# Two attentions and a mixture of experts on one core: scores from two float32r halves in two row tiles, the causal mask taken in VectorE's maximum, masked probabilities cleared by GpSimd, loops written out

## The chip, the core and the metric

The kernel runs on one core of a Trainium2 chip. Five engines work beside each other, each through its own queue of instructions in order, and wait for each other by semaphores: TensorE (PE; PEld are its weight loads), VectorE (DVE), ScalarE (ACT), GpSimd (POOL) and SyncE (SP), which issues most of the DMAs. The metric is the device time of one execution in microseconds (us), as the median of several runs; smaller is better.

## The reference

The input x has 2 batches of 1024 tokens with 128 features. It is normalised (`xn`), and three things are added:

```python
xn = _layernorm(x)
x = x + attn(xn) + ffn(xn)
# attn: 16 heads of 8 columns, q and k brought to length 1, no mask
q, k = _l2norm(q), _l2norm(k)
scores = g_scale * einsum('bhqd,bhkd->bhqk', q, k)
out = softmax(scores) @ v
# ffn: rmsnorm, rotary q and k, 4 key heads repeated for 16 query heads, causal mask
scores = where(causal, einsum(q, k) / sqrt(8), -inf)
x = x + softmax(scores) @ v @ wo
# then a top-2 mixture of 4 experts, hidden size 384
x = x + moe(rmsnorm(x))
```

The first attention is called *cos* below and the second *causal*.

## The kernel before

**Front.** Four chunks of 512 tokens are normalised, transposed and projected to q, k and v. A float32 value of q or k is then written as three bf16 parts (high, middle, low) and the high one again: 4 parts of 8 columns a head (`PARTS`, DVE lines L686 to L692, ACT lines L516 to L522, POOL line L432).

**Iterations.** An iteration is one batch and one group of four heads, so there are 8. It has 32 cos steps and 22 causal steps. A step is one filling of a *slot*, two of PSUM's eight banks (there are two slots, used in turn): PE writes scores of one tile of 128 keys against up to 1024 queries (`scores`, L1027), keys on the partitions. A product of q and k takes 72 rows of parts (`TERMS`), a bias row stands at row 96, and the matmul goes over all 128 rows. ACT turns the slot into probabilities with one exp of up to 1024 columns (L540), into one of the two buffers of `probs`. PE multiplies the probabilities with the values (`values`, L1041): half a tile is 512 queries of four heads in four column tiles of 32, in float32, with a column of ones that gives the sum of a row. The sums stay in two banks (`acc`).

**Jobs.** The last two banks (`aux`) are filled and emptied in turn by *jobs*, which PE fills (`aux_job`) and DVE empties (`empty_slot`, `normalise`): the transposes of q and k of the next iteration (L986, emptied at L705), the causal scores once more with queries on the partitions, of which DVE takes the row maximum (L994, with the mask added by a matmul, L999; reduced at L711), the transpose of the negated maxima (`neg_max`), and the transposes of the finished sums (L1005, L721, L723). SP lays the transposed parts out as rows with DMAs (`lay_out`, L319). The exp needs the maximum subtracted, so the maxima go through SP as two more rows of the causal queries.

**Mask.** In the causal steps DVE clears the probabilities above the diagonal (`zero_masked`, L733); for the last two key tiles the mask is added on PE (L1030).

**Order.** All queues are written by hand. A table (`COS_ISSUED`, `CAUSAL_JOB_STEPS`) says at which step a job is issued, and the products with the values of a tile follow the scores of the next one. PE's loop `Fori` has two iterations in its body and runs four times. POOL copies the next values into their padded buffers (L442, L449) and adds the cos result to x (L455).

**Tail.** After the last iteration: the projection of the causal attention, the gate, and the experts chunk by chunk.

Of the kernel before, what the change touches and what calls it, by code (L numbers as in the profile page):

```python
# [5 lines left out]
F32 = mybir.dt.float32  # L39
BF16 = mybir.dt.bfloat16  # L40
# [9 lines left out]
CT = 4  # L50
# [24 lines left out]
COS_STEPS = [(j, h, 1) for j in range(SEQ_TILES) for h in range(GROUP)]  # L75
CAUSAL_STEPS = ([(j, h, 1) for j in range(4) for h in range(GROUP)]
                + [(j, h, 2) for j in (4, 5) for h in (0, 2)] + [(6, 0, 4), (7, 0, 4)])
STEPS = len(COS_STEPS) + len(CAUSAL_STEPS)
ZEROED_TILES = 6
ZEROED_STEPS = sum(j < ZEROED_TILES for j, h, heads in CAUSAL_STEPS)  # L80
ROWS_CLEARED = 6
TURN = 3 * GROUP

PIECES = [(t, p, min((t + 1) * P - p * BANK, BANK)) for t in range(SEQ_TILES) for p in range(1 + t // 4)]
PACKED = {P: 4, 2 * P: 2, 3 * P: 1, 4 * P: 1}
MAXIMA = [[(t, p, w, h, PACKED[w]) for t, p, w in PIECES for h in range(pair, pair + 2, PACKED[w]) if PACKED[w] < 4]
          for pair in (0, 2)]
ALL_HEADS = [(t, p, w, 0, GROUP) for t, p, w in PIECES if PACKED[w] == GROUP]
FIRST_PAIR = [("max", 0, piece) for piece in ALL_HEADS + MAXIMA[0]]
EARLY = 4
COS_JOBS = FIRST_PAIR[EARLY:]  # L100
COS_JOBS.insert(1, ("out_causal", 1, 0))

COS_JOBS[7:7] = [("key", 0, 0), ("query", 0, 0)]
COS_JOBS += [("max", 1, piece) for piece in MAXIMA[1][:2]] + [("neg_max", 0, 0)]
COS_JOBS += [("max", 1, piece) for piece in MAXIMA[1][2:]] + [("cos", 0, 0), ("neg_max", 1, 0)]
CAUSAL_JOBS = [("cos", 1, 0), ("out_cos", 0, 0), ("out_cos", 1, 0)] + FIRST_PAIR[:EARLY] + [("out_causal", 0, 0)]

MAX_STEPS = 29
COS_ISSUED = ([0, 0] + [-(-(len(COS_JOBS) - 1) * (i + 1) // MAX_STEPS) for i in range(MAX_STEPS)]  # L110
              + [len(COS_JOBS)])
CAUSAL_JOB_STEPS = (0, 5, 6, 9, 11, 14, 16, 20)
CAUSAL_ISSUED = [sum(step <= i for step in CAUSAL_JOB_STEPS) for i in range(len(CAUSAL_STEPS))]
# [26 lines left out]

# [1146 lines left out]
```

## Time and profile before

| | |
|---|---|
| median of three runs | 784.09 us (784.05 to 785.6) |
| span of the profiled execution, first to last instruction | 780.7 us |
| PE busy | 691.8 us (89%) |
| ACT busy | 469.6 us (60%) |
| DVE busy | 442.5 us (57%) |
| POOL busy | 81.5 us (10%) |

The span is 3.4 us less than the median; that much lies around the first and the last instruction. Busy times are averages over the front (some 90 us), the iterations (to some 622 us) and the tail. A float32 product with the values is two records in the trace for one instruction of the kernel (1024 records for 512), a bf16 product one.

### The profile page before, as it was taken

Reading aid. Unit: us, or ns where it says so; the run is one execution under the profiler, and the core shown is the slowest. Engines: PE = TensorE matmul, PEld = TensorE weight load, DVE = VectorE, ACT = ScalarE, POOL = GpSimd, SP = SyncE. Lnnn points to the kernel's source line nnn. Section 1 sums busy time; section 2 is a strip of 40 time slices with the busy share of each in tenths; the row PEclk is TensorE's granted clock in tenths of the full one; section 3 lists DMA queues with packets and bytes.
Section 4 is the critical chain, followed back from the end, with each engine's and each line's share of the span. In section 5 each row is a group of like instructions: output and inputs, shape, how many; then the busy total and the mean of one; then the engine's idle time right before and its main releaser. Section 6 shows DMA issues by size and latency. Waiting matters only on the chain.

```text
span 780.7 us, 14508 instructions
## 1 busy us (share of the span) xinstructions
PE 691.8 (89%) x4525; PEld 299.1 (38%) x4590; DVE 442.5 (57%) x915; ACT 469.6 (60%) x547; POOL 81.5 (10%) x194
## 2 busy tenths in 40 slices
PE   0634399999989999998999999899999978999997
PEld 0323233333333333333333334333333444656564
DVE  7687566556556646655655665465566445333343
ACT  0254477777767777776777777677777742222221
POOL 9444400100100010010000001001000020000000
PEclk9976599999999999999999999999999999999999
DMA  6002110200101011020111102001010100000000
GB/s 197 1 0 59 41 39 5 60 21 19 46 18 39 17 46 36 4 61 11 33 29 34 39 11 53 18 23 42 21 40 21 41 1 1 1 13 14 0 13 13
DMA packets 22222, 23.05 MB, mean 30 GB/s; under 512 B 6452, under 2 KB 13748, under 8 KB 22172
## 3 DMA queue, kind: packets, MB, share of 16 engines
q1 hardware_dynamic: 21308, 22.01, 11.4%
q8 instruction: 41, 0.67, 0.4%
q10 hardware_dynamic: 864, 0.30, 0.2%
q14 instruction: 9, 0.07, 0.0%
HBM read 3.84 MB, written 1.05 MB: 6 GB/s over the span
## 4 chain that ended last, share of the span: by engine, by line
PE 81%; DVE 5%; issue 5%; SPq 3%; ACT 3%; DMA 1%; DVEq 1%; POOL 0%; ACTq 0%; POOLq 0%
PE ps L1041 24%; PE ps L1027 22%; PE ps L994 9%; PE ps L1239 6%; PE ps L1203 5%; PE ps L1204 5%; SPq L319 3%; PE ps L986 2%; PE ps L1005 2%; PE ps L999 2%; ACT probs L540 1%; PE ps L965 1%; DMA x_tok<-in_x 1%; PE ps L1209 1%; PE ps L1175 1%
## 5 line engine op out<-in xcount | busy, mean ns | idle before, releaser
L540 ACT ACTIVATE probs<-ps 128x1024 f32<-128x1024 f32 (+4 forms) x432 | 392.5, 958 | 142.6 <-PE ps L1027 117.7
L711 DVE TENSOR_REDUCE neg_piece<-ps 128x1 f32<-128x512 f32 (+3 forms) x308 | 200.5, 662 | 91.3 <-PE ps L999 49.5
L1027 PE MATMUL ps<-q_cos_t,k_cos_t 128*128 128x512 bf16 x471 | 144.8, 384 | 22.6 <-DMA q_causal_t<-parts_t_query 18.7
L1041 PE MATMUL ps<-probs,v_cos_pad 128*32 128x512 f32 x1024 | 136.6, 604 | 0.0
L994 PE MATMUL ps<-k_causal_t,q_causal_t 96*128 96x512 bf16 (+3 forms) x395 | 121.4, 330 | 12.3 <-issue 8.9
L1027 PE MATMUL ps<-q_causal_t,k_causal_t 128*128 128x512 bf16 (+3 forms) x364 | 85.5, 326 | 1.4
L588 ACT ACTIVATE probs<-ps 128x512 f32<-128x512 f32 x48 | 28.6, 597 | 93.3 <-PE ps L1204 93.2
L733 DVE TENSOR_TENSOR probs<-probs,keep 128x128 f32<-128x128 f32 (+1 forms) x160 | 51.7, 323 | 56.4 <-ACT probs L540 55.3
L1041 PE MATMUL ps<-probs,v_causal_pad 128*32 128x512 f32 (+3 forms) x768 | 81.8, 498 | 0.6
L994 PEld LDWEIGHTS ps<-k_causal_t,q_causal_t 96*128 96x128 bf16 x395 | 38.6, 98 | 95.9 <-DVE neg_piece L711 56.5
L1027 PEld LDWEIGHTS ps<-q_cos_t,k_cos_t 128*128 128x128 bf16 x516 | 42.6, 99 | 82.5 <-ACT probs L540 34.7
L937 DVE TENSOR_TENSOR probs<-probs,ps 128x512 f32<-128x512 f32 x48 | 33.0, 687 | 69.6 <-ACT probs L588 69.5
L1027 PEld LDWEIGHTS ps<-q_causal_t,k_causal_t 128*128 128x128 bf16 x384 | 28.2, 97 | 86.6 <-ACT probs L540 71.8
L1203 PE MATMUL ps<-probs,w 128*128 (+1 forms) x98 | 51.9, 612 | 2.4 <-DVE probs L937 2.3
L999 PE MATMUL ps<-mask_q,ident_b 128*128 128x128 bf16 x267 | 52.7, 225 | 0.0
L1204 PE MATMUL ps<-probs,w 128*128 (+1 forms) x98 | 51.0, 602 | 0.0
L1239 PEld LDWEIGHTS ps<-w,probs 128*128 128x128 f32 x384 | 44.4, 192 | 9.4 <-issue 9.3
L455 POOL TENSOR_TENSOR x_tok<-x_tok,att_cos 128x256 f32 x8 | 5.8, 728 | 390.9 <-DVE att_cos L723 390.9
L1239 PE MATMUL ps<-w,probs 128*128 128x128 f32 x384 | 45.9, 276 | 0.2 <-DVE probs L937 0.2
L1041 PEld LDWEIGHTS ps<-probs,v_cos_pad 128*32 128x32 f32 x1024 | 20.4, 108 | 33.8 <-issue 33.2
L742 DVE COPY out_t<-ps 128x512 f32<-128x512 f32 x32 | 21.9, 685 | 18.3 <-PE ps L1041 18.3
L999 PEld LDWEIGHTS ps<-mask_q,ident_b 128*128 128x128 bf16 x267 | 26.8, 100 | 13.9 <-issue 0.3
(144 smaller groups left out, 501.3 us busy)
## 6 DMA issues: line engine op xcount, KB each, us to landing
q_cos_t<-parts_t_q_cos SPq DMA_DIRECT2D x108, 48.0 KB
k_cos_t<-parts_t_k_cos SPq DMA_DIRECT2D x108, 48.0 KB
q_causal_t<-parts_t_query SPq DMA_DIRECT2D x108, 48.0 KB
w<-in_w SPq DMA_DIRECT2D x3, 768.0 KB, 7.2
k_causal_t<-parts_t_key SPq DMA_DIRECT2D x27, 48.0 KB
x_tok<-in_x SPq DMA_DIRECT2D x4, 256.0 KB, 4.3
out_dram<-x_tok SPq DMA_DIRECT2D x4, 256.0 KB, 2.3
q_causal_t<-neg_max_t SPq DMA_DIRECT2D x16, 8.0 KB
```

Of the source, the lines that this page charges most:

```text
L540: act.activation(probs[:, j % 2, h:h + heads, start:SEQ], step_view(n, j, heads, causal), ACT.Exp).then_inc(probs_ready, 1)
L588: act.activation(gated[k % 2], ps[:, k % 2, :], ACT.Silu).then_inc(experts_done["silus"], 1)
L711: dve.tensor_reduce(neg_piece[:, h:h + heads, t, piece], aux[k][:, 0:heads * width].rearrange("p (h n) -> p h n", h=heads), AX.X, ALU.max, ...
L733: dve.tensor_tensor(diagonal, diagonal, keep[:, :].unsqueeze(1).to_broadcast([P, heads, P]), ALU.min).then_inc(masked_probs_zeroed, 1)
L937: dve.tensor_tensor(hidden[e % 2][:, h, :], gated[k % 2], ps[:, 2 + k % 2, :], ALU.mult)\
L994: ins = pe.matmul(aux[k][:, i * width:(i + 1) * width], q_causal_t[parity][0:BIAS_ROW, h + i, t * P:(t + 1) * P], k_causal_t[parity][0:BIA ...
L999: ins = pe.matmul(aux[k][:, (i + 1) * width - P:(i + 1) * width], ident_b[:, :], mask_q[:, :], start=False, stop=True, skip_group_check=True)
L1027: ins = pe.matmul(s[:, at:at + n_cols], keys, queries[:, q0:q0 + n_cols], start=first, stop=True, skip_group_check=True)
L1041: ins = pe.matmul(acc[32 * h:32 * h + 32, half, at:at + hi - lo], v, probs[:, j % 2, h, lo:hi], start=(j == 0 and at == 0), stop=True, ski ...
L1203: pe.matmul(ps[:, k % 2, :], w_1[:, e, h * P:(h + 1) * P], tokens, start=True, stop=True)
L1204: pe.matmul(ps[:, 2 + k % 2, :], w_3[:, e, h * P:(h + 1) * P], tokens, start=True, stop=True)\
L1239: ins = pe.matmul(ps[:, 4 + e % 2, t * DIM:(t + 1) * DIM], hidden[e % 2][:, h, t * P:(t + 1) * P], w_2[:, e * HT + h, :], start=h == 0, st ...
```

## The change

- **Two halves.** q and k are written as two float32r halves instead of four bf16 parts: ACT rounds the first, DVE subtracts for the second. A product of q and k takes 32 rows, the shift of the maximum two more (`SCORE_ROWS`, 35). The halves stay 4 bytes wide.
- **Two heads at once.** Heads 0 and 2 lie on partitions 0 to 34 and heads 1 and 3 on 64 to 98, so two matmuls of a step are in two row tiles of 64 rows and write two different banks. A step is now two heads by up to 512 queries, or four heads where 256 or fewer are left: 32 cos steps, 20 causal steps.
- **Maximum.** The mask matmul is gone. Where a piece has a diagonal, DVE adds the mask and takes the minimum of the negated scores in one `tensor_tensor_reduce`; otherwise the old reduction stays. Fourteen of the 36 fillings are made for the next iteration, in its predecessor's causal stage (before: 4).
- **Zeroing.** POOL's `affine_select` clears the triangle of all four heads of a tile (8 an iteration), and copies values between the second and the third of them.
- **Order.** The `Fori` loops are gone, jobs are placed by `jobs_of`. The product with the values of a half follows its last step by two steps, or by three where it holds a diagonal.
- **Lay-out.** 20 DMAs for cos (24 before), 14 for rope (15), 4 for the maxima (2), with rows of 4 KB instead of 2 KB; q and k buffers are doubled for cos. The expert weights are loaded later, over the buffers of the halves.

```diff
-PARTS = 4
+HALVES = 2
+HALF_COLS = HALVES * HD
+PRODUCT_ROWS = 4 * HD
+MAX_ROWS = PRODUCT_ROWS + 1
+SHIFT_ROW = PRODUCT_ROWS + 1
+SCORE_ROWS = SHIFT_ROW + 2
+HEAD_ROWS = 64
...
+COS_STEPS = [(j, pair, half * BANK, BANK) for j in range(SEQ_TILES) for half in range(2) for pair in PAIRS]
...
+EARLY = 14
...
+            def lay_out_key(signal, to, base, of, first):
+                copy_rows(signal, to, base, of, first, HALF_COLS)
+                copy_rows(signal, to, base + HALF_COLS, of, first + HD, HD)
+                copy_rows(signal, to, base + HALF_COLS + HD, of, first, HD)
...
+                    triangle = probs[:, j % 2, :, j * P:(j + 1) * P]
+                    pool.affine_select(out=triangle, in_=triangle, compare_op=ALU.is_ge, fill=0.0, base=0,
+                                       pattern=[[0, GROUP], [1, P]], channel_multiplier=-1).then_inc(masked_zeroed, 1)
...
+                if q0 == max(0, kind * j * P) and heads[0] == 0 and tile >= 2:
+
+                    old_it, old = divmod(tile - 2, 2 * SEQ_TILES)
+                    act.wait_ge(value_units_done, old_it * UNITS_AN_ITERATION
+                                + units_through(old // SEQ_TILES, old % SEQ_TILES))
...
+                        if on_diagonal:
+                            ins = dve.tensor_tensor_reduce(
+                                out=masked_scores[:, k, at:at + keys], in0=scores, in1=mask_q[:, BANK - keys:BANK],
+                                scale=-1.0, scalar=BIG, op0=ALU.add, op1=ALU.min, accum_out=to)
+                        else:
+                            ins = dve.tensor_reduce(to, scores, AX.X, ALU.max, negate=True)
...
+                if n >= 2:
+                    pe.wait_ge(probs_ready, n - 1)
+                for h in heads:
+                    i, a = h % 2, h // 2
+                    rows = slice(i * HEAD_ROWS, i * HEAD_ROWS + SCORE_ROWS)
...
+                    ins = pe.matmul(slot(n)[:, i, at:at + width], rounded(keys[:, j * P:(j + 1) * P]),
+                                    rounded(queries[:, q0:q0 + width]), start=True, stop=True, skip_group_check=True)
...
+                    lag = 3 if kind == CAUSAL and half == j // CT else 2
+                    if units // UNITS_AN_ITERATION * STEPS + last_step + lag > n:
+                        break
+                    value_unit(units)
```

In PE's queue, cos stage, before: the scores of two steps (L1027, two halves of one head) with jobs of maxima between them (L994), then half a tile of products with the values (L1041). REGISTER_ALU rows compute the loop's counts.

```order
L1027 MATMUL ps<-q_cos_t,k_cos_t 128x512 x2
L975 REGISTER_ALU
L994 MATMUL ps<-k_causal_t,q_causal_t 128x512
L1124 REGISTER_ALU
L1128 REGISTER_ALU
L1041 MATMUL ps<-probs,v_cos_pad 32x512 x4
L1059 REGISTER_ALU
```

And now, at the same place (L988 are the scores, two heads; L960 the maxima; L1008 the values):

```order
L988 MATMUL ps<-q_cos_t,k_cos_t 128x512 x2
L960 MATMUL ps<-k_causal_t,q_causal_t 128x128
L960 MATMUL ps<-k_causal_t,q_causal_t 128x384
L988 MATMUL ps<-q_cos_t,k_cos_t 128x512 x2
L960 MATMUL ps<-k_causal_t,q_causal_t 128x512 x2
L1008 MATMUL ps<-probs,v_cos_pad 32x512 x4
```

The order is the same; the register rows and the mask rows (L999) are gone, and one filling can hold two pieces.

In PE's queue, end of an iteration, before: the products with the values of the causal tiles 6 (256 columns) and 7 (128), with the next iteration's first scores.

```order
L1030 MATMUL ps<-mask_k,ident_b 128x128
L1122 REGISTER_ALU
L1041 MATMUL ps<-probs,v_causal_pad 32x256 x4
L1054 ISA
L1027 MATMUL ps<-q_cos_t,k_cos_t 128x512 x2
L1059 REGISTER_ALU
L1027 MATMUL ps<-q_cos_t,k_cos_t 128x512 x2
L1041 MATMUL ps<-probs,v_causal_pad 32x128 x4
```

And now, from step 50 on (scores of tile 6 first; L968 are the transposes of a finished half):

```order
L988 MATMUL ps<-q_causal_t,k_causal_t 128x256 x4
L960 MATMUL ps<-k_causal_t,q_causal_t 128x512
L968 MATMUL ps<-ident,out_t 128x128 x4
L1008 MATMUL ps<-probs,v_causal_pad 32x512 x4
L988 MATMUL ps<-q_causal_t,k_causal_t 128x128 x4
L988 MATMUL ps<-q_cos_t,k_cos_t 128x512 x2
L1008 MATMUL ps<-probs,v_causal_pad 32x384 x4
L988 MATMUL ps<-q_cos_t,k_cos_t 128x512 x2
L1008 MATMUL ps<-probs,v_causal_pad 32x256 x4
L988 MATMUL ps<-q_cos_t,k_cos_t 128x512 x2
L1008 MATMUL ps<-probs,v_causal_pad 32x128 x4
```

The products with the values of tiles 4 to 7 (512, 384, 256, 128 columns) each stand one step later against the scores than before, behind scores that lie up to three steps ahead.

In DVE's queue, a piece of maxima before:

```order
L699 REGISTER_ALU
L711 TENSOR_REDUCE neg_piece<-ps 128x1
L699 REGISTER_ALU
L711 TENSOR_REDUCE neg_piece<-ps 128x1
L699 REGISTER_ALU
```

And now, two pieces with a diagonal (the second row of each reads the accumulated minimum):

```order
L696 ISA masked_scores,neg_piece<-ps,mask_q 128x128
L696 ISA neg_piece 128x1
L696 ISA masked_scores,neg_piece<-ps,mask_q 128x384
L696 ISA neg_piece 128x1
L696 ISA masked_scores,neg_piece<-ps,mask_q 128x128
```

A masked maximum is two instructions of DVE; 32 of an iteration's 48 pieces have a diagonal.

## Rows read from the trace of the kernel before

**Rows 1.** The page: span, and busy time of each engine.

```profile
span 780.7 us, 14508 instructions
PE 691.8 (89%) x4525; PEld 299.1 (38%) x4590; DVE 442.5 (57%) x915; ACT 469.6 (60%) x547; POOL 81.5 (10%) x194
```

**Rows 2.** Busy times in one iteration's length; start:end, length, engines, granted clock, DMA.

```profile
300.00:366.20 66.20, 62.48 (x459) 23.09 (x461) 38.58 (x82) 48.06 (x54) 3.14 (x17) 1.00 0.13 31
```

**Rows 3.** The chain that ended last, at two ends of PE's loop: start, us.

```profile
225.20 2.46 issue
...
357.57 2.40 issue
```

**Rows 4.** The same chain, PE's pieces around one iteration's end: start, us until the next.

```profile
215.36 1.00 PE ps L1041 x8
216.36 0.54 PE ps L1027 x2
...
217.12 0.36 PE ps L1041 x8
...
221.53 0.44 PE ps L1005 x4
...
228.05 0.43 PE ps L1027 x2
```

**Rows 5.** Groups of PE by shape, 300 to 440 us: busy us, mean ns of one.

```profile
L1027 PE MATMUL ps<-q_cos_t,k_cos_t 128*128 128x512 bf16 x128 | 38.8, 379 | 1.0 <-issue 0.3 <-ACT probs L540 0.3
...
L999 PE MATMUL ps<-mask_q,ident_b 128*128 128x128 bf16 x68 | 13.3, 220 | 0.0
...
L1005 PE MATMUL ps<-ident,out_t 128*128 128x128 f32 x32 | 4.9, 275 | 0.1
...
L986 PE MATMUL ps<-ident_b,parts_rope 128*128 128x128 bf16 x40 | 3.3, 221 | 0.0
```

**Rows 6.** The exps by shape, 300 to 440 us, and two in a row from the timeline.

```profile
L540 ACT ACTIVATE probs<-ps 128x1024 f32<-128x1024 f32 x84 | 81.7, 1021 | 29.4 <-PE ps L1027 26.9 <-remote 1.2 <-PE ps L1030 1.2
...
L540 ACT ACTIVATE probs<-ps 128x768 f32<-128x768 f32 x12 | 9.1, 808 | 2.8 <-PE ps L1027 2.8
...
304.42 1.94 ACT L540 ACTIVATE probs<-ps 128x1024 f32<-128x1024 f32 x2 [0.80 <-PE ps L1027]
```

**Rows 7.** DVE's groups by shape, 300 to 440 us.

```profile
L711 DVE TENSOR_REDUCE neg_piece<-ps 128x1 f32<-128x512 f32 x51 | 34.5, 690 | 12.0 <-PE ps L994 9.9 <-PE ps L999 1.7
...
L733 DVE TENSOR_TENSOR probs<-probs,keep 128x128 f32<-128x128 f32 x32 | 9.5, 297 | 11.2 <-ACT probs L540 10.9
...
L742 DVE COPY out_t<-ps 128x512 f32<-128x512 f32 x8 | 5.5, 685 | 4.6 <-PE ps L1041 4.6
...
L794 DVE CAST neg_max_parts<-neg_max 128x16 bf16<-128x16 f32 x4 | 0.7, 175 | 0.1
```

**Rows 8.** POOL: one select of 128 columns (timeline), the copies of values (300 to 440 us).

```profile
1.80 0.29 POOL L377 TENSOR_SCALAR_AFFINE_SELECT ident<-ident 128x128 f32<-128x128 f32 x1 [0.23 <-POOL keep L374]
...
L442 POOL COPY v_cos_pad<-v_cos 128x32 f32 x16 | 2.7, 222 | 0.1
```

**Rows 9.** SP: twelve lay-out DMAs in a row (timeline); issue to landing (the DMA view).

```profile
303.02 9.05 SPq L319 DMA_DIRECT2D q_causal_t<-parts_t_query  x12
...
q_cos_t<-cos_shift SPq DMA_DIRECT2D x1, 8.0 KB, 2.2
```

**Rows 10.** The front and the first exps, timeline: start, us.

```profile
29.68 1.02 ACT L494 ACTIVATE probs<-ps 128x1024 f32<-128x1024 f32 x1 [6.58 <-PE ps L969]
...
39.32 1.23 DVE L686 TENSOR_TENSOR probs<-probs,parts_cos 128x1024 f32<-128x1024 f32 x1 [0.31 <-ACT parts_cos L516]
...
43.91 1.02 ACT L494 ACTIVATE probs<-ps 128x1024 f32<-128x1024 f32 x1 [1.35 <-DVE parts_rope L692]
...
80.23 9.04 SPq L319 DMA_DIRECT2D q_causal_t<-parts_t_query  x12
...
88.33 1.94 ACT L540 ACTIVATE probs<-ps 128x1024 f32<-128x1024 f32 x2 [1.28 <-PE ps L1027]
```

**Rows 11.** The last exp, timeline.

```profile
621.57 0.60 ACT L540 ACTIVATE probs<-ps 128x512 f32<-128x512 f32 x1 [0.75 <-PE ps L1030]
```

More of the change, by code:

```diff
@@ L94 @@
[L94 to L113, printed above, removed]
@@ new lines @@
+STEPS = len(COS_STEPS) + len(CAUSAL_STEPS)
+COS, CAUSAL = 0, 1
+ALL_STEPS = [(COS, *step) for step in COS_STEPS] + [(CAUSAL, *step) for step in CAUSAL_STEPS]
+UNITS = []
+for _n, (_kind, _j, _heads, _q0, _width) in enumerate(ALL_STEPS):
+    _half = _q0 // BANK
+    if UNITS and UNITS[-1][:3] == (_kind, _j, _half):
+        UNITS[-1] = (_kind, _j, _half, _n)
+    else:
+        UNITS.append((_kind, _j, _half, _n))
+UNITS_AN_ITERATION = len(UNITS)
+COS_UNITS = sum(u[0] == COS for u in UNITS)
+MASKS = SEQ_TILES
@@ new lines, with jobs_of @@
+PAIR_FILLS = len(MAXIMA) // 2
+EARLY = 14
+FIRST_JOBS = [("cos", 0, 0), ("cos", 0, 1), ("rope", 0, 0), ("rope", 0, 1)] + [(k, 0, h, f) for k, h, f in MAXIMA[:EARLY]]
+def jobs_of(it):
+    last = it == ITERS - 1
+    cos = [("out_causal", it - 1, 1)] if it else []
+    if not last:
+        cos += [("rope", it + 1, 0), ("rope", it + 1, 1)]
+    cos += [(k, it, h, f) for k, h, f in MAXIMA[EARLY:PAIR_FILLS]] + [("neg_max", it, 0)]
+    cos += [(k, it, h, f) for k, h, f in MAXIMA[PAIR_FILLS:]] + [("neg_max", it, 1)]
+    steps = 26
+    out = [(5 + n * (steps - 5) // len(cos), job) for n, job in enumerate(cos)]
+    if not last:
+        out += [(27, ("cos", it + 1, 0)), (29, ("cos", it + 1, 1))]
+    out += [(34, ("out_cos", it, 0)), (36, ("out_cos", it, 1))]
+    if not last:
+        out += [(37 + n, (k, it + 1, h, f)) for n, (k, h, f) in enumerate(MAXIMA[:EARLY])]
+    out += [(50, ("out_causal", it, 0))]
+    return sorted(out, key=lambda x: x[0])
@@ L131, in build, with last_max @@
+JOBS = [(0, job) for job in FIRST_JOBS]
+for _it in range(ITERS):
+    JOBS += [(_it * STEPS + step, job) for step, job in jobs_of(_it)]
+JOBS += [(ITERS * STEPS + 4, ("out_causal", ITERS - 1, 1))]
+JOB_OF = {job: n for n, (step, job) in enumerate(JOBS)}
+N_FIRST = len(FIRST_JOBS)
+def last_max(it, pair):
+    kind, head, fill = MAXIMA[(pair + 1) * PAIR_FILLS - 1]
+    return JOB_OF[(kind, it, head, fill)]
+LAID = {"cos": 16 * 5 * GROUP, "rope": 16 * (2 * GROUP + 6), "neg_max": 16 * 2}
 def build(nc, x, wq_cos, wk_cos, wv_cos, g_scale, g1, g2, wq, wk, wv, wo, gate, w1, w2, w3,
@@ L524, in _ @@
+                act.wait_ge(rope_steps, 4 * c + 4)
+                act.activation(rounded(rope_parts[:, :, 0, :]), rope_a.rearrange("p (h d) -> p h d", d=HD), ACT.Copy)\
+                   .then_inc(first_halves, 1)
             copy_xt(0)
             save_xn(0)
[L526 to L541 removed]
@@ L727, in zero_masked @@
[L727 to L742 removed]
+                    fill, at = JOBS[n][1][3], 0
```

955 lines of the change are left out of this document (436 added, 519 removed).

## The prediction

> **What bounds the kernel now.** First the page's busy times: PE works 691.8 of 780.7 us, the others 60% or less [rows 1]. The profiled execution ends 3.4 us under the median of the runs (780.7 against 784.09), so I sum against the span and add 3.4. Then the chain that ended last: its two waits named "issue", of 2.46 and 2.40 us at 225.20 and 357.57 [rows 3], are the ends of PE's loop, two iterations apart. So an iteration lasts (357.57 - 225.20) / 2 = 66.2 us. In such a length PE is busy 62.5, ACT 48.1, DVE 38.6 and POOL 3.1, at a granted clock of 1.00, that is 2.4 GHz [rows 2]. The chain inside an iteration is PE's own pieces one behind another. PE bounds the eight iterations, and each us taken from PE counts until another queue is longer or PE has to wait.
>
> **PE's rates.** Two 512-column bf16 scores take 0.43 us, and 0.54 behind values [rows 4]: one column a cycle, 0.215 for 512, and 0.11 for the change out of the four column tiles. Four products with values take 1.00 for 512 columns and 0.36 for 128 [rows 4], so about 0.15 + 0.85 x w / 512; with the 0.11 a half tile is 1.11. A transpose of 128 float32 columns is 0.44 / 4 = 0.11 [rows 4]. A bf16 one is about 0.055 by the column rate. Records overlap, so their means (0.379 for 512 columns) are no step times [rows 5].
>
> **PE's sum, before and after, per iteration.**
> - Cos scores: 64 x 0.215 = 13.8. After: 32 pairs. If two row tiles run beside each other at one column a cycle, a pair is 0.215 + 0.02 for the second one's start: 7.5.
> - Causal scores: 18,432 columns are 7.7, mask 0.4. After: half, with starts 4.3.
> - Maxima: 18,432 columns 7.7 and 32 masks x 0.055 = 9.4. After: the same columns one after another, the masks gone, 8.4.
> - Values: 16 x 1.11 + 10.7 for the causal ones = 28.4, unchanged.
> - Transposes: 36 bf16 and 16 float32 ones, two small ones: 4.0. After: 32 float32 ones, two small: 3.7.
> - Changes of tiling: 10 transposing jobs an iteration now stand between row-tiled products, two changes each. The nearest rows are the 0.11 and 0.15 around values [rows 4], so 20 x 0.1 = 2.0; bounds 0 and 3.0.
>
> Before: 63.7, or 64.7 once 1.5 of the 66.2 go to the loop's end and its refilling (half of 2.4, and 0.3). After: 54.3.
>
> By the Trainium skill ("TensorEngine Tiling (Array Packing)", section "Key Properties") a change of tiling mode drains TensorE. That speaks against this change; the trace agrees around values [rows 4], and a full drain at each of the 20 changes is the upper bound above.
>
> **The other engines after.** ACT: an exp of 1024 columns is 1.94 / 2 = 0.97 [rows 6]. The 512-column exp, 0.60 [rows 11], and the step from 768 to 1024 columns (0.808 to 1.021 [rows 6]) give some 0.12 a call, so 32 x 0.97 + 17.7 = 48.8. DVE: 0.690 for 512 columns, 0.297 for 128 [rows 7], so 1.02 ns a column and 0.17 a piece; 48 pieces are 26.8. The masked maximum has no row. Its floor is the plain reduction of the same piece. Its ceiling is twice the rate per column. I take the floor, since the copy from PSUM, which also writes 512 elements, takes 0.685, as long as the reduction [rows 7]. Its second instruction, the read of the accumulated value, lies between 0.1 and the smallest row, 0.175 [rows 7]; I take 0.175, and 32 make 5.6. With copies (8.2), normalising (2.2) and the shift (1.4) DVE has 44 an iteration. The 8 clearings of 128 columns of four heads leave DVE (16 x 0.297 = 4.8) and go to POOL: 512 elements between 0.61 (0.29 [rows 8] and the column step of ACT) and 1.16 (4 x 0.29); I take 0.8, 6.4 an iteration, on an engine busy 3.1 of 66.
>
> **Where PE waits, by stages of an iteration.** No queue sum reaches 54.3, but slots and jobs tie the queues together.
> - Steps 0 to 4: few jobs, ACT sets the pace, 5 x 0.97 = 4.9.
> - Steps 5 to 26: PE 22 x 0.235 + 11 x 1.11 + 22 fillings 5.1 + 22 transposes and tilings 2.5 = 25.0. Each pair's last filling must be reduced (0.69 and a read), then three small DVE steps (3 x 0.18) come before PE's transpose of the shift, behind which scores and values queue: 1.2 twice. Where five second fillings share a step, DVE keeps a bank 0.3 too long. 28.7.
> - Steps 27 to 31: ACT again, 5.2.
> - Steps 32 to 51: PE 20.2. POOL's first clearings and its copies of values (0.222 each [rows 8]) keep tiles 1 and 2 some 0.5. At the end (the order rows of PE from step 50 on) the values of tiles 4 to 7 stand three steps behind, so the exp of step 50 waits for a product that stands behind score 50, a filling and four transposes; score 52 waits for that exp, the next exp for the next product, and so on. Exp (0.3 to 0.97) and product (0.36 to 1.0) alternate instead of overlapping for four steps: about 3. 24 in all.
> - Accumulator reads that no wait hides: 0.9.
>
> Sum 63.7 against 66.2: 2.5 gained an iteration, although PE's work shrinks by 10. PE idles for DVE and for the end of the iteration.
>
> **Front, first iteration, end.** A chunk of the front lasts 43.91 - 29.68 = 14.2 [rows 10], held together by DVE's and ACT's part-making, where an operation on 1024 columns takes 1.02 to 1.23; two of the six steps go, some 2.5 a chunk, 10 in all (bounds 4 and 10). First exp at 78 instead of 88.3 [rows 10]. But iteration 0 now has nothing made ahead: 14 DMAs for rope at 9.05 / 12 = 0.755 [rows 9] are 10.6 and the landing 2.2, which end at about 91 while cos runs on. Then 14 fillings with 20 pieces, 16 of them masked, stand after step 1 in PE's queue, ahead of all further scores: 7168 columns x 1.02 ns + 20 x 0.17 + 16 x 0.175 = 13.4 on DVE. Iteration 0 is some 24 longer than the others: 88. Iterations 1 to 6: 6 x 63.7 = 382. The last, with no jobs for a next one: 58. The last exp then ends at 78 + 88 + 382 + 58 = 606, against 621.57 + 0.60 [rows 11]: 16 earlier. Tail: the same work; one us more for the last transposes ahead of it, one less without loops. Span 765, **768 us** with 3.4.
>
> **Rivals.**
> 1. *Row tiles do not overlap.* No row of before has two row tiles. Then cos scores are again 13.8 and causal 7.7: PE 64, less what fills today's waits: 7 more an iteration, 768 + 54 = **822**, slower. It turns to a loss once more than 2 of the 10 us of overlap are missing.
> 2. *A 4-byte operand streams at two cycles a column.* The float32 transposes take 0.11, the bf16 scores per 128 columns 0.055 [rows 4], and the records of a float32 transpose, a mask and a bf16 transpose of 128 columns (275, 220, 221 ns) stand 0.055 apart too [rows 5]; that speaks for it. Scores and maxima gain 20 on PE, 13 of it over the waits: 768 + 8 x 12.6 = **869**.
> 3. *The masked maximum runs at half rate.* 16 us more on DVE in an iteration, about 7 past what PE waits anyway: **825**. The copy's full speed out of PSUM [rows 7] speaks against it.
> 4. *The waits dissolve.* The products at the end and the shift don't hold PE: 54.3 and 3 of waits, 768 - 7 x 6.5 = **722**.
>
> On rival 2 the Trainium skill ("FP8 and Floating Point Precision", section "TensorE Precision Notes") says that true FP32 takes four passes, and that a reduced FP32 reads 4 bytes and truncates. The full float32 products with values, 0.85 for four of 512 columns in four tiles, and two records each [rows 4], agree with several passes; no run here shows the reduced one.
>
> **Chances.** Forecast 0.60 (748 to 788, from the bounds: reads 0.1, tiling 0 or 3.0, front 4, POOL 0.61 or 1.16); rival 1 0.12, rival 2 0.09, rival 3 0.10, rival 4 0.09. The range 728 to 826 leaves out rival 2, rival 4's fast half and a little more. A measurement tells about 0.2% from no change. The forecast's upper end reaches 784 with some 0.05 of its chance, 0.03 of it within 0.2%. Faster 0.64, same 0.03, slower 0.33.
>
> **What would show it.** Right: an iteration of 63 to 64; PE busy about 54 in it, with waits of some 3 at its end and 1 at each shift; pairs of scores 0.235 apart; masked maxima of 512 at 0.69; iteration 0 near 88; last exp at 606. Wrong: pairs at 0.43 (rival 1) or 0.86 (rival 2), masked maxima at 1.2 (rival 3), a last wait of PE for POOL, or a granted clock under 1.00 in the iterations, since PE rests more than before.

## The result: slower, 834.8 us, and TensorE's clock with it

The changed kernel takes 834.8 us in the median of four executions (823.5 to 844.4), against 784.1, which is 1.065 times as long. By the two fast executions among the four (823.5 and 832.3) the ratio is 1.054, 95% interval 1.047 to 1.061. The forecast was 768 us in a range of 728 to 826, and faster. The four executions lie far apart, and in step with TensorE's mean granted clock: 823.5 us at 0.906, 832.3 at 0.895, 837.4 at 0.884, 844.4 at 0.872; the trace of before has 0.966. The trace is that of the 837.4 us. It answers to [rows 1]; the last line is PE's granted clock in 40 slices of the span, in tenths.

```profile
span 835.6 us, 10927 instructions
PE 701.7 (84%) x4076; PEld 306.0 (37%) x4076; DVE 388.3 (46%) x1074; ACT 456.0 (55%) x520; POOL 117.6 (14%) x253
...
PEclk9875565899998996998999999899955599999999
```

In before the same line has low values in the front alone:

```profile
PEclk9976599999999999999999999999999999999999
```

DVE lost 54 us of work and PE 450 instructions, as the change says, and yet PE is busy 10 us longer: its instructions last longer. A table of stretches shows where (start:end, length, busy time of PE, PEld, DVE, ACT and POOL, granted clock, DMA). The first line is a rest before the first maxima, the second a part of iteration 0, the third iteration 1, the fourth most of iteration 7.

```profile
76.50:86.00 9.50, 0.00 (x0) 0.00 (x0) 0.00 (x0) 0.98 (x2) 0.00 (x0) 0.50 0.53 83
109.00:153.00 44.00, 41.77 (x169) 14.20 (x165) 14.63 (x47) 20.08 (x21) 0.00 (x0) 0.50 0.09 14
180.56:248.91 68.35, 60.26 (x418) 23.41 (x418) 33.86 (x104) 48.62 (x52) 7.92 (x26) 0.98 0.18 28
608.00:661.00 53.00, 50.95 (x209) 16.15 (x201) 15.64 (x50) 26.85 (x28) 0.63 (x1) 0.50 0.00 1
```

For 44 us of iteration 0 and 53 us of iteration 7 PE is busy nearly all the time and works at 1.2 GHz; in iterations 1 to 6 there are five shorter falls, of 3 to 14 us. The timeline shows what PE did before the fall at 109 us. It waited 1.41 us for DVE's third small step of the shift; its next products with values (L1008) take 1.76 us to the next instruction instead of 1.00.

```profile
107.79 0.18 DVE L725 TENSOR_TENSOR neg_max<-neg_piece 128x16 f32<-128x16 f32 x1
108.00 0.17 DVE L731 CAST neg_max_parts<-neg_max 128x16 fp32r<-128x16 f32 x1
108.21 0.17 DVE L733 TENSOR_TENSOR neg_max_parts<-neg_max,neg_max_parts 128x16 fp32r<-128x16 f32 x1
...
108.44 0.33 PE L956 MATMUL ps<-ident,neg_max_parts 128*128 128x128 f32 x1 [1.41 <-DVE neg_max_parts L733]
...
108.70 1.84 PE L1008 MATMUL ps<-probs,v_cos_pad 128*32 128x512 f32 x8
...
110.47 0.80 PE L988 MATMUL ps<-q_cos_t,k_cos_t 35*128 35x512 f32 x2
```

One iteration of this trace (the same view), from 460.06 to 526.91, ran at full clock throughout. Its stages are those of the prediction: steps 0 to 4, 5 to 26, 27 to 31, 32 to 51, and the whole.

```profile
460.06:465.05 4.99, 3.85 (x31) 1.80 (x32) 0.73 (x2) 4.74 (x6) 0.21 (x1) 1.00 0.00 0
465.05:495.10 30.05, 26.67 (x178) 9.99 (x179) 18.51 (x57) 21.25 (x24) 0.00 (x0) 1.00 0.18 28
495.10:500.60 5.50, 5.26 (x38) 1.67 (x30) 1.83 (x3) 4.83 (x7) 0.00 (x0) 1.00 0.12 20
500.60:526.91 26.31, 22.91 (x178) 9.54 (x178) 12.77 (x45) 17.82 (x22) 7.74 (x25) 1.00 0.23 37
460.06:526.91 66.85, 58.69 (x418) 22.99 (x418) 33.84 (x104) 48.64 (x53) 7.95 (x26) 1.00 0.18 29
```

So there are two losses: even at full clock an iteration is 66.85 us, not 63.7, which is 25 us in eight iterations, and much of the kernel isn't at full clock, which is most of the other 46 of the 71 us between the forecast span and this one.

### The profile page after: what moved, and what is told of

Its sections match the earlier page's. It is cut to its first block, busy times and chain, and to the rows that moved or that the text cites. A ratio compares the mean times of both kernels' runs of the same rounds, so it can differ in the third digit from the quotient of the medians.

```text
span 835.6 us, 10927 instructions
## 1 busy us (share of the span) xinstructions
PE 701.7 (84%) x4076; PEld 306.0 (37%) x4076; DVE 388.3 (46%) x1074; ACT 456.0 (55%) x520; POOL 117.6 (14%) x253
## 4 chain that ended last, share of the span: by engine, by line
PE 73%; DVE 12%; ACT 10%; issue 2%; SPq 1%; DMA 1%; DVEq 0%; ACTq 0%
PE ps L1008 27%; PE ps L988 17%; ACT probs L552 8%; PE ps L960 8%; PE ps L1096 5%; PE ps L1082 4%; PE ps L1083 4%; PE ps L954 2%; DVE masked_scores L696 2%; DVE neg_piece L700 2%; PE ps L968 2%; SPq L318 1%; PE ps L923 1%; DMA x_tok<-in_x 1%; PE ps L956 1%
## 5 line engine op out<-in xcount | busy, mean ns | idle before, releaser
L552 ACT ACTIVATE probs<-ps 128x1024 f32<-128x1024 f32 (+2 forms) x416 | 389.9, 990 | 214.2 <-PE ps L988 179.7
L988 PE MATMUL ps<-q_cos_t,k_cos_t 35*128 35x512 f32 x512 | 137.8, 533 | 33.3 <-ACT probs L552 19.1
L1008 PE MATMUL ps<-probs,v_cos_pad 128*32 128x512 f32 x1024 | 164.4, 719 | 0.0
L696 DVE CUSTOM_DVE_ANT_0 masked_scores<-ps,mask_q 128x128 bf16<-128x128 f32 (+3 forms) x256 | 113.6, 488 | 88.8 <-PE ps L960 87.9
L960 PE MATMUL ps<-k_causal_t,q_causal_t 33*128 33x512 f32 (+3 forms) x384 | 114.2, 397 | 27.4 <-DMA q_causal_t<-parts_t_rope 10.4
L988 PEld LDWEIGHTS ps<-q_cos_t,k_cos_t 35*128 35x128 f32 x512 | 60.2, 215 | 174.1 <-ACT probs L552 120.6
L700 DVE TENSOR_REDUCE neg_piece<-ps 128x1 f32<-128x512 f32 x128 | 84.9, 688 | 48.8 <-PE ps L960 48.8
L988 PE MATMUL ps<-q_causal_t,k_causal_t 35*128 35x512 f32 (+3 forms) x384 | 77.5, 419 | 15.3 <-ACT probs L552 14.3
L960 PEld LDWEIGHTS ps<-k_causal_t,q_causal_t 33*128 33x128 f32 x384 | 68.5, 209 | 51.0 <-DVE neg_piece L696 24.2
L1008 PE MATMUL ps<-probs,v_causal_pad 128*32 128x512 f32 (+3 forms) x768 | 85.4, 518 | 0.9 <-ACT probs L552 0.8
L988 PEld LDWEIGHTS ps<-q_causal_t,k_causal_t 35*128 35x128 f32 x384 | 38.0, 190 | 96.3 <-ACT probs L552 72.8
L1082 PE MATMUL ps<-probs,parts_cos 128*128 128x512 f32 x96 | 49.6, 599 | 2.2 <-DVE probs L901 1.9
L1083 PE MATMUL ps<-probs,parts_cos 128*128 128x512 f32 x96 | 49.1, 593 | 0.0
L1096 PE MATMUL ps<-parts_rope,probs 128*128 128x128 f32 x384 | 45.7, 276 | 1.5 <-DVE probs L901 1.4
L1008 PEld LDWEIGHTS ps<-probs,v_cos_pad 128*32 128x32 f32 x1024 | 21.6, 116 | 36.9 <-issue 28.7
```

Of the source, the lines that this page charges most:

```text
L552: act.activation(step_probs(n), step_scores(n), ACT.Exp).then_inc(probs_ready, 1)
L696: ins = dve.tensor_tensor_reduce(out=masked_scores[:, k, at:at + keys], in0=scores, in1=mask_q[:, BANK - keys:BANK], scale=-1.0, scalar=BI ...
L700: ins = dve.tensor_reduce(to, scores, AX.X, ALU.max, negate=True)
L960: ins = pe.matmul(aux[k][:, at:at + keys], rounded(q_causal_t[it % 2][rows, a // 2, t * P:(t + 1) * P]), rounded(k_causal_t[it % 2][rows, ...
L988: ins = pe.matmul(slot(n)[:, i, at:at + width], rounded(keys[:, j * P:(j + 1) * P]), rounded(queries[:, q0:q0 + width]), start=True, stop= ...
L1008: ins = pe.matmul(acc[32 * h:32 * h + 32, half, at:at + hi - lo], v, probs[:, j % 2, h, lo:hi], start=j == 0, stop=True, skip_group_check= ...
```

## The experiments

Two theories on the clock stood at the start. **Rests:** PE waits more than before, and its waits bring the clock down. **Rows:** a score now goes over 35 rows of the array and a maximum over 33 (before: 128 and 96), and that is why the clock is low. A third said that the waits themselves cost the time and the clock only goes along.

**1. The loops alone.** The kernel before, with every loop written out and nothing else.

```diff
-            with sp.Fori(0, ITERS // 2) as pair:
+            for pair in range(0, ITERS // 2):
```

> The kernel before with its loops written out and nothing else. The prediction put the loop's ends at 2.4 us in every second iteration and some 0.3 of refilling: 8 x 1.3 to 1.5 us less, 772 to 774 us, at the clock of before. If a loop's end hides other work that PE must do anyway, 778 to 784.

Measured: 770.5 us, ratio 0.980 (0.975 to 0.984). An iteration is 64.6 us, with PE busy 64.4 of it. The loop's price was read nearly rightly from [rows 3]. All of what the other edits bring must be measured against 770.5, not 784.

**2. 64 rows in the scores.** Rows 35 to 63 of q are zero, so the result is the same.

```diff
-                    rows = slice(i * HEAD_ROWS, i * HEAD_ROWS + SCORE_ROWS)
+                    rows = slice(i * HEAD_ROWS, (i + 1) * HEAD_ROWS)
```

> The changed kernel; each score product goes over all 64 rows of its row tile instead of 35 (the added rows of q are zero). Columns, order and waits are the same. If the low clock comes from PE's rests alone (clock theory), nothing moves: 823 to 845 us, mean clock 0.87 to 0.91. If it matters how many rows of the array a product uses (width theory), the stretches at half clock in the first and the last iteration get shorter and the time falls under 815 us.

Measured: 797.1 us (795.7 to 798.6), mean clock 0.946. Nothing but the number of rows differs, and 38 us are gone by the medians, 26 if the fastest execution of the changed kernel is taken. Iteration 0 falls from 105.0 to 87.3 us (88 had been forecast), iteration 7 from 82 to 62. PE waits for the first shift of iteration 0 as in the changed kernel (1.42 us, up to 107.60), and the clock stays at 1.00 behind it. It still falls around each iteration's end, for 3 to 7 us, but it comes back. So rests alone don't explain the long stretches, and rows have a part in them.

**3. Products in the rests.** Full float32 products, read by nobody, before the first maxima and before four score steps around an iteration's end.

```diff
+            def warm(job, width, times):
+                pe.wait_ge(aux_read, job + 1)
+                for _ in range(times):
+                    pe.matmul(aux[job % 2][:, 0:width], ident[:, :], mask_q[:, 0:width], start=True, stop=True,
+                              skip_group_check=True)
...
+                    if n >= STEPS - 2 and n % STEPS in (STEPS - 2, STEPS - 1, 0, 1):
+                        warm(job, 256, 1)
...
+                    warm(4, BANK, 5)
```

> The changed kernel with products added that nobody reads: five full float32 ones of 512 columns before the first maxima, where PE rests 10 us, and one of 256 columns before each of the four score steps around an iteration's end, where PE rests 0.5 to 1.1 us four times. Clock theory (the rests lower the clock, and the half clock costs some 60 us): mean clock over 0.95, 775 to 795 us although PE does 4 x 0.43 us more an iteration. Rival (the order of the waits costs the time and the clock is a bystander): 835 to 850 us.

Measured: 850.6 us, mean clock 0.90 in its trace. By the expectations that is the rival's number. But the experiment was weaker than meant: a rest of 1.14 us was left at an iteration's end, and those at the shift stayed.

```profile
320.43 0.64 PE L1008 MATMUL ps<-probs,v_causal_pad 128*32 128x256 f32 x8
322.22 0.49 PE L988 MATMUL ps<-q_cos_t,k_cos_t 35*128 35x512 f32 x2 [1.14 <-ACT probs L552]
```

It tells only that more work in some of the rests doesn't hold the clock.

**4. The end of an iteration in another order.** The products with the values of causal tiles 4 to 7 come two steps behind the scores, and four transposes move from step 50 to step 5 of the next iteration.

```diff
-                    lag = 3 if kind == CAUSAL and half == j // CT else 2
+                    lag = 3 if kind == CAUSAL and half == j // CT and j < CT else 2
...
-    cos = [("out_causal", it - 1, 1)] if it else []
+    cos = [("out_causal", it - 1, 0), ("out_causal", it - 1, 1)] if it else []
...
-    out += [(50, ("out_causal", it, 0))]
```

> The changed kernel with two moves in the order: the products with the values of the causal tiles 4 to 7 come two steps behind their scores instead of three, and the transposes of the finished causal half 0 go from step 50 to step 5 of the next iteration. At full clock an iteration of 66.8 us should lose the 3 us of rests at its end: 63 to 64. Clock theory: with the rests gone the five short falls of the clock after an iteration's end go too, some 20 us more; 785 to 800 us in all, since the first and the last iteration keep theirs. Order theory without the clock: 8 x 3 = 24 less, 800 to 812 us, falls as before. If the rests only move: 830 or more.

Measured: 871.1 us (863.4 to 873.2), clock 0.82: none of the three. The long rests at the end are gone, and the clock now falls in the middle of the cos steps of iterations 0 to 6, for 34 to 41 us. This is iteration 2, up to the fall, at half clock, and after it:

```profile
257.71:275.75 18.04, 15.35 (x108) 6.33 (x110) 7.31 (x19) 12.23 (x14) 1.81 (x3) 0.99 0.20 31
275.75:309.68 33.93, 31.35 (x122) 10.42 (x122) 13.16 (x41) 15.48 (x16) 0.00 (x0) 0.50 0.05 9
309.68:336.21 26.53, 25.01 (x194) 10.15 (x194) 13.54 (x44) 21.07 (x24) 6.14 (x23) 1.00 0.26 40
```

In PE's timeline the rest ahead of the fall is the wait for the shift again. The products with values at 276.51 run at half clock: four records take 1.08 us there, and eight take 1.07 at 274.12.

```profile
273.38 0.33 PE L955 MATMUL ps<-ident,neg_max_parts 128*128 128x128 f32 x1 [1.18 <-DVE neg_max_parts L732]
273.64 0.55 PE L959 MATMUL ps<-k_causal_t,q_causal_t 33*128 33x128 f32 x2
274.12 1.07 PE L1007 MATMUL ps<-probs,v_cos_pad 128*32 128x512 f32 x8
...
276.51 1.08 PE L1007 MATMUL ps<-probs,v_cos_pad 128*32 128x512 f32 x4
```

An iteration has two shifts, one for each pair of heads, and this one is the first. The changed kernel comes to its first shift without a wait in iterations 1 to 6, and waits for the second alone:

```profile
472.41 0.33 PE L956 MATMUL ps<-ident,neg_max_parts 128*128 128x128 f32 x1
...
492.35 0.33 PE L956 MATMUL ps<-ident,neg_max_parts 128*128 128x128 f32 x1 [1.18 <-DVE neg_max_parts L733]
```

Only in its iterations 0 and 7 does it wait for the first shift (1.41 us up to 108.44, 1.00 up to 606.86), and these are the two with the long half clock, which starts within 0.5 us of the wait's end. The order of run 4, with one more job ahead of the first shift, has a wait of 1.2 us there in iterations 1 to 6 too, and half clock 2 us behind each. So run 4 took rests from the end of an iteration and brought a new one into its cos steps. It isn't a rule without exception: in iteration 7 of run 4 PE waits 1.41 us for the first shift and the clock stays at 1.00.

**5 and 6. Wide rows in the maxima too, alone and with the new end.** The shift goes to rows 62 and 63, so a maximum goes over 62 rows and a score over 64.

```diff
-MAX_ROWS = PRODUCT_ROWS + 1
-SHIFT_ROW = PRODUCT_ROWS + 1
+MAX_ROWS = 62
+SHIFT_ROW = 62
```

> The changed kernel with the two shift rows moved from rows 33 and 34 to 62 and 63, so that scores go over 64 rows and maxima over 62; rows between are zero in q. The run with 64 rows in the scores alone took 797.1 us (64 of 128 rows' worth, maxima still 33). Width theory: the falls of 3 to 6 us that were left in each iteration go or shrink: 785 to 795 us. If the rests alone cause those falls: 795 to 799, falls as they were.

> The same with the order at an iteration's end changed (products with the values of causal tiles 4 to 7 two steps behind, the transposes of causal half 0 moved to step 5). Its effect at full clock, which could not be seen before, since the clock was at half for 34 of 78 us of an iteration: 3 us an iteration, 24 in all, so 761 to 771 us. If the clock falls again as it did with 35 and 33 rows: 850 or more. If the rests only move into the next steps: 785 to 795.

Measured: 795.4 us for the rows alone, as with 64 rows in the scores, so the maxima's rows add nothing that shows. With the new end 778.7 us, ratio 0.990 (0.987 to 0.993). Runs 4 and 6 have one order and differ by zero rows alone: 871.1 and 778.7 us. In run 6 both waits of 1.2 us for the shift are there in iterations 1 to 6, and from 101 us on the clock stays at 1.00 up to the last exp, but for 3 us in iteration 7. An iteration:

```profile
360.02:425.64 65.62, 58.16 (x422) 23.21 (x418) 33.91 (x104) 48.73 (x53) 7.94 (x25) 1.00 0.30 65
```

But the new end was to give 3 us an iteration, and 66.85 became 65.62: 1.2. PE's waits from 425 to 491 us (total, times, longest) say where the rest is; two of them are for the shift, where the changed kernel has one:

```profile
PE ps L955 <- DVE neg_max_parts L732: 2.4, 2, 1.2
PE ps L987 <- ACT probs L551: 2.1, 5, 0.6
PE ps L959 <- DVE neg_piece L699: 1.5, 3, 0.5
PE ps L959 <- DVE neg_piece L695: 1.1, 2, 0.6
```

**7. The first maxima beside the cos steps.** The order of run 6, and the 14 fillings of iteration 0 in steps 8 to 26.

```diff
-FIRST_JOBS = [("cos", 0, 0), ("cos", 0, 1), ("rope", 0, 0), ("rope", 0, 1)] + [(k, 0, h, f) for k, h, f in MAXIMA[:EARLY]]
+FIRST_JOBS = [("cos", 0, 0), ("cos", 0, 1), ("rope", 0, 0), ("rope", 0, 1)]
...
-    out = [(5 + n * (steps - 5) // len(cos), job) for n, job in enumerate(cos)]
+    first = 5 if it else 8
+    out = [(first + n * (steps - first) // len(cos), job) for n, job in enumerate(cos)]
```

> The run before in this list with one more move: the 14 fillings of maxima that stood behind step 1 of the first iteration, where PE waits some 10 us for the lay-out and then fills and reduces for 10 us more, come in steps 8 to 26 beside cos scores. Iteration 0 then loses the rest of 10 us, but its DVE has 42 pieces' work in 19 steps: 8 to 16 us less than the run before it, 748 to 760 us. If DVE's work sets iteration 0 either way: no gain.

Measured: 778.9 us, no gain. Its iteration 0 has a half clock from 105 to 126 us, behind a wait of 1.77 us for the first shift, and lasts 86.0 us (84.3 in run 6). So with 64 rows too the clock can fall for long; the rest is longer here.

**8. Few rows in the kernel before.** Loops written out, scores over 70 rows, maxima over 33. It leaves out the bias rows and part of a product.

```diff
-                        keys, queries = k_cos_t[:, h, j * P:(j + 1) * P], q_cos_t[:, h, :]
+                        keys, queries = k_cos_t[0:70, h, j * P:(j + 1) * P], q_cos_t[0:70, h, :]
...
-                                        q_causal_t[parity][0:BIAS_ROW, h + i, t * P:(t + 1) * P],
+                                        q_causal_t[parity][0:33, h + i, t * P:(t + 1) * P],
```

> The kernel before with its loops written out, score products over 70 of their 128 rows and maxima over 33 of 96. It leaves out the bias rows and part of the product, so only its time is read. Instructions, columns and order are those of the run with the loops alone (770.5 us, clock 0.964), and PE hardly rests. Width theory in its strong form (few rows are enough to lower the clock): half clock inside the iterations, over 790 us. Width and rests together (few rows only keep the clock from coming back after a rest): 768 to 773 us, clock 1.00 in the iterations.

```profile
298.13 0.27 PE L994 MATMUL ps<-k_causal_t,q_causal_t 96*128 96x256 bf16 x1
298.24 0.22 PE L999 MATMUL ps<-mask_q,ident_b 128*128 128x128 bf16 x1
298.30 0.27 PE L994 MATMUL ps<-k_causal_t,q_causal_t 96*128 96x256 bf16 x1
```

and with 33 rows 0.22 and 0.16:

```profile
310.31 0.28 PE L994 MATMUL ps<-k_causal_t,q_causal_t 33*128 33x256 bf16 x1
310.53 0.23 PE L999 MATMUL ps<-mask_q,ident_b 128*128 128x128 bf16 x1
310.69 0.28 PE L994 MATMUL ps<-k_causal_t,q_causal_t 33*128 33x256 bf16 x1
```

By this reading a change of tiling is 0.10 to 0.11 us of PE, each way, where the prediction had taken 0.1 from [rows 4]. It agrees with the Trainium skill ("TensorEngine Tiling (Array Packing)", section "Key Properties"), which says that a change of tiling mode drains TensorE. An iteration at full clock is 72.82 us, 8.2 more than with the loops alone; iteration 0 is 15.7 longer, with the half clock in it.

**9. The shift later.** The order of run 6, and the transposes of the negated maxima two fillings or two steps later, so that DVE is done when PE comes to them.

```diff
-    cos += [(k, it, h, f) for k, h, f in MAXIMA[EARLY:PAIR_FILLS]] + [("neg_max", it, 0)]
-    cos += [(k, it, h, f) for k, h, f in MAXIMA[PAIR_FILLS:]] + [("neg_max", it, 1)]
+    cos += [(k, it, h, f) for k, h, f in MAXIMA[EARLY:PAIR_FILLS + 2]] + [("neg_max", it, 0)]
+    cos += [(k, it, h, f) for k, h, f in MAXIMA[PAIR_FILLS + 2:]]
...
+    out += [(28, ("neg_max", it, 1))]
```

> The run with the wide rows and the changed end of an iteration (778.7 us, 65.6 an iteration), with one more move: the two transposes of the negated maxima come two fillings (first pair) and two steps (second pair) later in PE's queue. PE waited 1.2 us for DVE at each. If the waits were the price, 2.4 less an iteration: 63.2, and 760 us in all, clock as before or better. If something else is late at the same place (maxima, slots of ACT), under 0.8 an iteration: 772 to 779.

Measured: 754.1 us, ratio 0.958 (0.954 to 0.961), at an iteration of 63.08 us, 2.5 less than in run 6; the waits for the shift were the price.

```profile
345.24:408.32 63.08, 58.49 (x420) 23.18 (x420) 33.80 (x104) 48.66 (x53) 7.94 (x26) 1.00 0.31 68
```

**10. Run 9 with the move of run 7.**

> The same with the first 14 fillings in steps 8 to 26 of iteration 0 instead of behind its step 1. Without them PE rests 10 us; with them beside the cos scores iteration 0 had a half clock for 23 us in an earlier run, which took the gain. If the later shift keeps the clock up there: 8 to 12 us less than the run without this move. If the clock falls again: within 3 us of it.

Measured: 749.9 us, ratio 0.956 (0.949 to 0.964), the lowest median of the study; the gain is 4 of the 8 to 12 us, and its executions (748.8 to 759.9) overlap those of run 9 (753.3 to 755.2). Half clock in iteration 0 is down to its first 7 us and two stretches of 3 us.

**11. The masked maximum alone.** The kernel before with its loops written out; the mask leaves PE for VectorE.

```diff
-                        if piece == t // 4:
-                            ins = pe.matmul(aux[k][:, (i + 1) * width - P:(i + 1) * width], ident_b[:, :], mask_q[:, :],
-                                            start=False, stop=True, skip_group_check=True)
...
+                    if piece == t // 4:
+                        for i in range(heads):
+                            ins = dve.tensor_tensor_reduce(
+                                out=masked_scores[:, k, i * width:(i + 1) * width],
+                                in0=aux[k][:, i * width:(i + 1) * width], in1=mask_q[:, BANK - width:BANK],
+                                scale=-1.0, scalar=BIG, op0=ALU.add, op1=ALU.min,
+                                accum_out=neg_piece[:, h + i, t, piece:piece + 1])
```

> The kernel before with its loops written out (770.5 us, PE busy 64.4 of an iteration's 64.6) and of the change only the maximum: the 32 mask products of an iteration leave PE, and VectorE adds the mask in its masked minimum, 32 more reads of 0.08 us. PE's sum falls by 32 x 0.055 = 1.8 us an iteration, DVE has 39 of 64.6 and takes 2.6 more: 8 x 1.8 = 14 less, 756 us, clock 1.00 in the iterations. If VectorE is late with banks: no gain, 768 to 772.

Measured: 757.2 us, ratio 0.962 (0.959 to 0.966). An iteration is 63.06, PE busy 62.71 of it: 1.6 less than with the loops alone, on the forecast.

```profile
343.47:406.53 63.06, 62.71 (x446) 21.18 (x442) 39.53 (x124) 49.01 (x55) 3.08 (x17) 1.00 0.13 32
```

**12. The order of run 9 with few rows.** Its `MAX_ROWS` and `SHIFT_ROW` are those of the changed kernel again.

> The order of the run of 754.1 us (end of an iteration and both transposes of the shift moved), but with the rows of the changed kernel again: 35 in a score, 33 in a maximum. The longest rests of PE in the iterations are gone in this order. If the rests alone let the clock fall, it stays at 1.00 in the iterations as with 64 rows: 752 to 758 us. If few rows are enough for a low clock in this kernel, half clock for much of the cos steps as in the run with the changed end alone (871.1 us): 800 us or more.

Measured: 758.4 us, ratio 0.964 (0.958 to 0.969). The clock stays at 1.00 in iterations 2 to 6 with 35 and 33 rows (one of them in the view of stretches below); one of four executions, with a clock of 0.929 instead of 0.953 to 0.959, took 773.3.

```profile
285.80:348.89 63.09, 58.47 (x420) 23.18 (x420) 33.79 (x104) 48.65 (x52) 7.98 (x26) 1.00 0.19 31
```

Run 4 differs from it only in where the shift stands: 871.1 against 758.4 us. Runs 4, 6, 9 and 12 have one order at the end and differ in rows and in the shift's place: few rows and waits 871.1, 64 rows and waits 778.7, few rows without the waits 758.4, 64 rows without them 754.1. So a rest at the shift or at the end can start a fall, and few rows can keep the clock down behind it. Either taken away, most of the loss goes.

## Why the prediction was wrong, step by step

The forecast span was 764.5 us, the profiled one is 835.6: 71 more.

| | forecast | trace | more |
|---|---|---|---|
| first exp | 78 | 75.5 | -2.5 |
| iteration 0 | 88 | 105.0 (75.5 to 180.6) | 17 |
| iterations 1 to 6 | 382 | 416.0 (to 596.6) | 34 |
| iteration 7 | 58 | 82.1 (to 678.7) | 24 |
| tail | 158.5 | 156.9 | -1.6 |

- **The step that failed is the rate under every term: a granted clock of 1.00.** It was read from [rows 2], in which PE is busy 62.5 of 66.2 us. The change cuts PE's work and puts waits in its place, so a row of the old order couldn't vouch for it. The prediction's last sentence named the case and gave it neither a price nor a chance. The runs show in its place half clock for 44 us of iteration 0 and 53 of iteration 7, and a mean of 0.884. With 64 rows in the scores and everything else equal, 38 of the 51 us that lie between 784 and 835 go; iteration 0 is then 87.3, as forecast.
- **An iteration at full clock: 66.85 instead of 63.7.** By stages, steps 0 to 4 are 4.99 (4.9 forecast), 5 to 26 are 30.05 (28.7), 27 to 31 are 5.50 (5.2), 32 to 51 are 26.31 (24); the 0.9 of accumulator reads isn't seen, at 0.083 each in place of 0.175 (DVE is busy 33.8, not 44). Part of the rest is PE's first pair of scores after values. The pair at 498.15 below and the next one take 0.72 until the values at 498.87; 2 x 0.235 and a change into the column tiles of 0.1 would be 0.57. In the kernel with the loops alone the pair after values takes 0.44 (293.96 to 294.40), no more than elsewhere. I had read the 0.11 of [rows 4], which go by the ends of records, as the way out of the column tiles, but by the starts the cost is on the way in (292.65 and 0.22 for the maximum make 292.87; the values start at 292.96). The new kernel has both. Some 0.1 more for each of 28 half tiles is 2.8 an iteration, an estimate from these rows.

The changed kernel, PE's timeline:

```profile
497.15 1.07 PE L1008 MATMUL ps<-probs,v_cos_pad 128*32 128x512 f32 x8
498.15 0.80 PE L988 MATMUL ps<-q_cos_t,k_cos_t 35*128 35x512 f32 x4
498.87 1.07 PE L1008 MATMUL ps<-probs,v_cos_pad 128*32 128x512 f32 x8
```

The kernel before with the loops written out:

```profile
292.65 0.38 PE L994 MATMUL ps<-k_causal_t,q_causal_t 96*128 96x512 bf16 x1
292.96 1.07 PE L1041 MATMUL ps<-probs,v_cos_pad 128*32 128x512 f32 x8
293.96 0.60 PE L1027 MATMUL ps<-q_cos_t,k_cos_t 128*128 128x512 bf16 x2
294.40 0.38 PE L994 MATMUL ps<-k_causal_t,q_causal_t 96*128 96x512 bf16 x1
```

- **The waits were right in mechanism, and one of them was counted twice.** At an iteration's end exp and product alternate as forecast: the exps at 522.60, 525.12 and 526.91 wait 1.79, 1.50 and 1.19 us for products with values.

```profile
521.47 1.06 PE L1008 MATMUL ps<-probs,v_causal_pad 128*32 128x512 f32 x8
...
522.60 1.02 ACT L552 ACTIVATE probs<-ps 128x1024 f32<-128x1024 f32 x1 [1.79 <-PE ps L1008]
...
524.20 0.85 PE L1008 MATMUL ps<-probs,v_causal_pad 128*32 128x384 f32 x8
525.12 0.60 ACT L552 ACTIVATE probs<-ps 128x512 f32<-128x512 f32 x1 [1.50 <-PE ps L1008]
...
526.91 1.02 ACT L552 ACTIVATE probs<-ps 128x1024 f32<-128x1024 f32 x1 [1.19 <-PE ps L1008]
```

  The wait for the shift is 1.2 us, as forecast, but at full clock PE meets it once an iteration (492.35 above) and not twice, so steps 5 to 26 are some 2.5 us over the forecast in other places. Moving the shift and the end took 3.8 us from an iteration (66.85 to 63.08 in run 9).
- **The row tiles overlap, and the halves run at one column a cycle.** Rivals 1 and 2 are out: a pair after values takes 0.33 us until the next instruction, with what the way out of the column tiles costs, not 0.43 or 0.86:

```profile
474.38 0.50 PE L988 MATMUL ps<-q_cos_t,k_cos_t 35*128 35x512 f32 x2
474.71 0.46 PE L960 MATMUL ps<-k_causal_t,q_causal_t 33*128 33x256 f32 x4
```

  The 4-byte operand costs no second pass. That agrees with the Trainium skill ("FP8 and Floating Point Precision", section "TensorE Precision Notes"), which gives four passes to true FP32 and says of a reduced FP32 only that it is read as 4 bytes and truncated.
- **The masked maximum runs at full rate.** 512 columns take 0.690 us, as the plain reduction does, so rival 3 is out; run 11 shows that part of the change alone to be worth 13 us over the loops.
- **POOL's clearing** of 512 elements takes 0.635 us (0.8 taken), and no wait of PE on it shows in the full-clock iteration.
- **Loops written out: 13.6 us by run 1**, 12 by the prediction's 1.5 an iteration. By the profiled spans it is 11.7 (780.7 to 769.0). The 3.4 us that the forecast adds to its span are 1.8 in the changed kernel (837.4 against 835.6) and in run 1 (770.8 against 769.0); the profiled execution of before was a short one. The loops are the larger part of what the forecast called the gain, and had nothing to do with the rest of the change.

What stays open: the 0.1 us after values was read from rows and not isolated. The trace has a weight load of 0.19 us for a score of 35 rows in 4-byte numbers (PEld), where a bf16 one has 0.099, which would fit; no run separates the type from the row tile. The long falls of the changed kernel go with the wait at the first shift, in iterations 0 and 7 alone, but why the clock falls behind some rests and not behind others of the same length is open: of the six waits of 1.2 us for the second shift in iterations 1 to 6, one has a fall behind it.

## What to carry to other kernels

Where a change takes work from a TensorE that is always busy, the clock of the old trace is no given: price the new waits twice, once as time and once as a fall of the clock, and look at the granted clock first when a result is slower than the sum. If it fell, look for the rest ahead of the fall, and try more rows (zero ones will do) and a later place for the waiting instruction; here either gave back most of it. Measure the independent parts of a change alone: two of these, the loops and the masked maximum, gave 27 us by themselves, on the old scores (757.2). With its order mended the whole change is at 754.1 (run 9), and the intervals of the two overlap (0.954 to 0.961 and 0.959 to 0.966): the halves in two row tiles took 4 us of PE's work from an iteration and nothing clear from the time.

## What the hardware did that was not expected

- Rows that hold only zeros moved the time by 38 us in one order (834.8 to 797.1) and by 92 us in another (871.1 to 778.7), at the same instructions and columns.
- With 35 and 33 rows, a single rest of 1.0 to 1.4 us on a TensorE that is otherwise busy was followed by half clock, from 0.3 to 2.3 us after it (108.9 and 607.2, and 275.5 in run 4), for 34 to 55 us in which PE was busy 92 to 96% of the time; other rests of that length were not. The Trainium skill ("TensorE: Matmul & The Clock Gate", section "A second HAM failure mode: psum-queue depth-cycling") tells of short rests between groups of products that let the clock swing; the trace agrees, and shows that such a rest can cost much more than itself.
- Between neighbours over 128 rows, a bf16 product over 33 rows took 0.10 to 0.11 us more on each side than one over 96: 8.2 us an iteration (72.82 against 64.62), some 66 of the 73 us between runs 8 and 1. The other 7 lie in iteration 0, where the clock came back 14 us later.
- With products over few rows (70 and 33) the clock stayed at 1.2 GHz although PE did not rest: 11.7 us of run 8, from 99.0 to 110.7, with PE busy in all of them.
